# Four groups of first loads with a wait for each engine, and the zeroing of carried tiles moved behind the first rows of the feed-forward stage

## The diff under test

The loads of the delta stage signal on four semaphores instead of one: the first two windows of x (`early_loaded`), Wq/Wk/Wv (`wide_loaded`), the narrow weights Wdec, Wb and Wmix (`narrow_loaded`), and the rest (`weights`). Wo is issued later than before, just ahead of the tables, and Wdec ahead of Wb and Wmix. GpSimd's first copies wait for x alone. TensorE waits for the wide weights before its first projection, for three folds (those made from the narrow weights) before the second, and for the rest before `averages` of window 0. VectorE zeroes tiles before it waits for any load. ScalarE first does an `activation` with Tanh on a spare one-column tile, and waits for `weights` before it evicts the first projections.

In the feed-forward stage GpSimd zeroes the carried tiles in its first `tables_in`, after the first `rows_in` and `carry_x`; TensorE waits for them at its first `scores` and ScalarE at its first `v_ahead`.

```diff
+        spare = sb("spare", [P, 1])
+        early_loaded, wide_loaded, narrow_loaded = fsem("early_loaded"), fsem("wide_loaded"), fsem("narrow_loaded")
-        N_WEIGHTS = 15 + B
+        N_WEIGHTS = 8 + 1
@@ TensorE, delta stage
-            pe.wait_ge(folded, 5)
-            pe.wait_ge(zeroed, N_ZEROED)
...
                     pe.wait_ge(*bank_for_projections(fb_read, fbm_read, w, b))
+                    if w == 0 and b == 0:
+                        pe.wait_ge(wide_loaded, 16 * 3)
...
                     pe.wait_ge(*bank_for_projections(fc_read, fcm_read, w, 2 * b))
+                    if w == 0 and b == 0:
+                        pe.wait_ge(folded, 3)
...
             def averages(w, g):
+                if w == 0:
+                    pe.wait_ge(folded, 5)
+                    pe.wait_ge(zeroed, N_ZEROED)
@@ VectorE, delta stage
-            dve.wait_ge(weights, 16 * N_WEIGHTS)
-
+            dve.memset(wgate[:], 0.0).then_inc(gathered, 1)
+            for g in range(2):
+                dve.memset(gate[g][:], 0.0).then_inc(zeroed, 1)
+            for b in range(B):
+                dve.memset(St[b][:], 0.0).then_inc(zeroed, 1)
+            dve.wait_ge(narrow_loaded, 16 * 3)
+            dve.wait_ge(gathered, 1)
             dve.tensor_copy(wdecw...)
+            dve.tensor_copy(wgate[:, :, 0:AH], wmix[:]).then_inc(folded, 1)
+            dve.tensor_copy(wgate[:, :, BETA_AT:BETA_AT + AH], wbeta[:]).then_inc(folded, 1)
+            dve.wait_ge(weights, 16 * N_WEIGHTS)
             dve.tensor_scalar(woA...)
             dve.tensor_scalar(mhalf[:], mbias[:], 0.5, None, ALU.mult).then_inc(folded, 1)
-            (the same memsets and copies, which stood here)
@@ ScalarE, delta stage
-            act.wait_ge(folded, 5)
-            act.wait_ge(zeroed, N_ZEROED)
+            act.activation(spare[:], nhalf[:, 0:1], ACT.Tanh)
...
             def projected(w, g, b):
                 act.wait_ge(*fb_full(w, b))
+                if isinstance(w, int) and w == 0 and b == 0:
+                    act.wait_ge(weights, 16 * N_WEIGHTS)
+                    act.wait_ge(zeroed, N_ZEROED)
...
             def averages(w, g):
+                if isinstance(w, int) and w == 0:
+                    act.wait_ge(folded, 5)
@@ GpSimd, delta stage
-            pool.wait_ge(weights, 16 * N_WEIGHTS)
+            pool.wait_ge(early_loaded, 16 * B)
             pool.wait_ge(zeroed, N_ZEROED)
...
             def averages(w, g):
+                if isinstance(w, int) and w == 0:
+                    pool.wait_ge(weights, 16 * N_WEIGHTS)
@@ SyncE, delta stage: the order of the loads
+            x, two windows of each batch          -> early_loaded
+            Wq, Wk, Wv                            -> wide_loaded
+            Wdec, Wb, Wmix                        -> narrow_loaded
+            rms_w (2), conv_q/k/v, conv_mix, mix_bias, Wo, tables -> weights
@@ TensorE, feed-forward stage
-        pe.wait_ge(carries_zero, 6)
         pe.wait_ge(t["loaded0"], 16 * N_FRONT)
...
         def scores(l, w, b, part):
+            if isinstance(w, int) and (l, w, b, part) == (0, 0, 0, 0):
+                pe.wait_ge(carries_zero, 3 * B)
@@ ScalarE, feed-forward stage
         def v_ahead(l, w, b):
+            if isinstance(w, int) and (l, w, b) == (0, 0, 0):
+                act.wait_ge(carries_zero, 3 * B)
@@ GpSimd, feed-forward stage
         def tables_in(l, w, b):
             n = n_of(l, w, b)
+            if isinstance(w, int) and (l, w, b) == (0, 0, 0):
+                for c in range(B):
+                    pool.memset(yT[c][:, 0:1], 0.0).then_inc(carries_zero, 1)
+                    pool.memset(V[c][:, 0, :], 0.0).then_inc(carries_zero, 1)
+                    pool.memset(kT[c][:, :, 0, :], 0.0).then_inc(carries_zero, 1)
+                pool.wait_ge(carries_zero, 3 * B)
...
-        for b in range(B):
-            pool.memset(yT[b][:, 0:1], 0.0).then_inc(carries_zero, 1)
-            pool.memset(V[b][:, 0, :], 0.0).then_inc(carries_zero, 1)
-            pool.memset(kT[b][:, :, 0, :], 0.0).then_inc(carries_zero, 1)
-        pool.wait_ge(carries_zero, 3 * B)
         pool.wait_ge(t["loaded0"], 16 * N_FRONT)
```

More of the change, by code:

```diff
@@ L540, in _ @@
             dve.tensor_scalar(mhalf[:], mbias[:], 0.5, None, ALU.mult).then_inc(folded, 1)
[L541 to L546, removed]
-            for b in range(B):
-                dve.memset(St[b][:], 0.0).then_inc(zeroed, 1)
             dve.wait_ge(zeroed, N_ZEROED)
@@ L980, in rows, with load @@
                 return t.rearrange("b (w p) d -> b p w d", p=P)[b]
-            def load(out, src):
-                sp.dma_start(out, src, allow_slow_non_contiguous=True).then_inc(weights, 16)
+            def load(out, src, loaded=weights):
+                sp.dma_start(out, src, allow_slow_non_contiguous=True).then_inc(loaded, 16)
             x_sb = X[:].rearrange("p (b w d) -> p b w d", b=B, w=NW)
             for b in range(B):
-                load(x_sb[:, b, 0:EARLY], rows(a["x"], b)[:, 0:EARLY])
+                load(x_sb[:, b, 0:EARLY], rows(a["x"], b)[:, 0:EARLY], early_loaded)
             for i, name in enumerate(("Wq", "Wk", "Wv")):
-                load(wA[:, :, i * D:(i + 1) * D], a[name].rearrange("(k p) n -> p k n", p=P))
-            for tile, name in ((wbeta, "Wb"), (wmix, "Wmix"), (wdec, "Wdec"), (woA, "Wo")):
-                load(tile[:], a[name].rearrange("(k p) n -> p k n", p=P))
+                load(wA[:, :, i * D:(i + 1) * D], a[name].rearrange("(k p) n -> p k n", p=P), wide_loaded)
+            for tile, name in ((wdec, "Wdec"), (wbeta, "Wb"), (wmix, "Wmix")):
+                load(tile[:], a[name].rearrange("(k p) n -> p k n", p=P), narrow_loaded)
             for e in range(2):
@@ L997, in _ @@
             load(mbias[:], a["mix_bias"].rearrange("(p o) -> p o", o=1))
+            load(woA[:], a["Wo"].rearrange("(k p) n -> p k n", p=P))
             load(tables[:], a["tables"].rearrange("p (i k) -> p i k", k=P))
```

## What the kernel has to compute

```python
def _L0_attn_ref(x, Wq, Wk, Wv, conv_q, conv_k, conv_v, Wb, Wdec, Wmix, conv_mix, mix_bias, rms_w, Wo):
    q = silu(silu(short_conv(x @ Wq, conv_q)))      # causal, 4 taps, x is 2 x 2048 x 256
    k = silu(silu(short_conv(x @ Wk, conv_k)))
    v = silu(short_conv(x @ Wv, conv_v))
    beta, gamma = sigmoid(x @ Wb), sigmoid(x @ Wdec)
    mix = sigmoid(silu(short_conv(x @ Wmix, conv_mix)) + mix_bias)
    o_d, S = delta_rule_chunkwise(q, k, v, beta)    # 4 heads of 64, state carried along the sequence
    ema, _ = ema_rule(v, gamma)                     # s = gamma*s + (1-gamma)*v
    o = rms_norm((1 - mix) * o_d + mix * ema, rms_w)
    return o.reshape(b, l, 256) @ Wo

def _layer(x, ...):                                 # twice
    h = shift_token(x)                              # second half of the features comes from the row before
    q, k, v = split(h @ wqkv)                       # 8 heads of 64
    q, k = rotary_xpos(l2norm(q) * qs, l2norm(k) * ks)
    x = x + local_attention(q, k, v) @ wo           # windows of 128, each looks at itself and the one before
    h = layernorm(shift_token(x)) * lg + lb
    a, g = split(h @ w1 + b1)
    return x + (a * gelu(g)) @ w2 + b2

x = layernorm(x + _L0_attn_ref(x, ...))
x = layernorm(x + _L0_ffn_ref(x, ...))
```

## Where the time went without the edit

| | us |
|---|---|
| median of 3 runs | 2279.6 |
| lowest, highest | 2276.52, 2280.38 |
| the profiled execution's own time | 2278.76 |
| its span in the trace | 2276.9 |
| busy: TensorE matmul / VectorE / ScalarE / GpSimd | 2071.2 / 1670.9 / 1274.2 / 1179.9 |
| delta stage, up to the last write of its normed rows | 0 to about 738 |
| feed-forward stage | from about 738 to the end |

### Its profile

The page is one execution under the profiler, slowest core; times in us unless marked ns, Lnnn a source line. Parts: engine busy times, 40 slices in busy tenths (PEclk is TensorE's granted clock), DMA queues, the critical chain, the costliest instruction groups (busy, mean ns, idle before and its releaser), DMA issues.

```text
span 2276.9 us, 60782 instructions
## 1 busy us (share of the span) xinstructions
PE 2071.2 (91%) x19232; PEld 1649.7 (72%) x19232; DVE 1670.9 (73%) x5114; ACT 1274.2 (56%) x3406; POOL 1179.9 (52%) x1767
## 2 busy tenths in 40 slices
PE   4899999999976799999999999999999999999997
PEld 4688887888865477777777777777677777777775
DVE  3798999989984467667676767677777777777774
ACT  3566665666641356555565556565555555555552
POOL 1446455454552554545454554555565655556562
PEclk9899999999987799999999999999999999999998
DMA  3000000000003200000000000000000000000000
GB/s 103 1 6 8 8 6 10 6 6 11 6 33 108 78 2 0 0 0 0 0 0 0 0 0 0 0 2 11 15 9 13 10 9 14 9 14 9 11 12 10
DMA packets 33481, 30.69 MB, mean 13 GB/s; under 512 B 10382, under 2 KB 32228, under 8 KB 33380
## 3 DMA queue, kind: packets, MB, share of 16 engines
q1 hardware_dynamic: 33380, 29.32, 4.1%
HBM read 20.92 MB, written 8.39 MB: 13 GB/s over the span
## 4 chain that ended last, share of the span: by engine, by line
PE 50%; ACT 5%; issue 5%; DVE 4%; POOL 2%; DVEq 1%; ACTq 0%; POOLq 0%
PE f_H L1333 13%; PE f_H L1345 8%; PE f_F L1214 6%; PE f_F L1215 6%; ACT L1623 3%; PE f_O L1276 3%; PE f_T L1262 3%; PE f_O L1290 3%; PE f_F L1224 2%; PE f_S L1249 2%; ACT f_E L1623 2%; PE f_H L1336 1%; PE f_H L1320 1%; POOL f_rstd L1748 1%; DVE f_E L1445 1%
## 5 line engine op out<-in xcount | busy, mean ns | idle before, releaser
L1431 DVE CUSTOM_DVE_ANT_0 f_masked<-r_mask,f_S 128x192 f32<-128x192 f32 x512 | 154.6, 348 | 151.7 <-PE f_S L1249 151.7
L1623 ACT ACTIVATE f_E<-f_masked,f_nmax 128x192 f32<-128x192 f32 x512 | 227.9, 447 | 25.1 <-DVE f_nmax L1431 17.7
L1445 DVE TENSOR_SCALAR f_E<-f_E,f_rsum 128x192 f32<-128x192 f32 x512 | 213.1, 457 | 9.1
L1700 POOL TENSOR_TENSOR f_rn<-f_rf,r_nhalf 128x8 f32<-128x8 f32 x128 | 214.0, 1672 | 10.7
L1739 POOL COPY f_V<-f_V 128x512 f32<-128x512 f32 x64 | 39.2, 613 | 300.0 <-PE f_O L1290 300.0
L1706 POOL TENSOR_TENSOR f_rot<-f_rc,f_rs 128x512 f32<-128x512 f32 x128 | 162.8, 1272 | 51.1 <-DVE f_rs L1417 51.1
L1333 PEld LDWEIGHTS f_H<-f_zT,f_w 128*128 128x128 f32 x1280 | 158.2, 196 | 33.2 <-DVE f_zT L1491 16.2
L1452 DVE COPY f_ET<-f_T 128x384 f32<-128x384 f32 x256 | 140.5, 549 | 56.3 <-PE f_T L1262 53.2
L1333 PEld LDWEIGHTS f_H<-f_zT,r_w 128*128 128x128 f32 x1280 | 154.8, 192 | 30.7 <-issue 15.3
L1582 ACT ACTIVATE f_sq<-f_F 128x512 f32<-128x512 f32 x128 | 76.4, 597 | 176.5 <-PE f_F L1215 176.5
L1333 PE MATMUL f_H<-f_zT,f_w 128*128 128x128 f32 x1280 | 159.3, 281 | 3.3 <-DVE r_uT L1501 1.7
(11 more groups left out here) (238 smaller groups left out, 5922.4 us busy)
## 6 DMA issues: line engine op xcount, KB each, us to landing
x_norm<-r_X SPq DMA_DIRECT2D x32, 128.0 KB, 1.7
f_xn<-x_norm SPq DMA_DIRECT2D x32, 128.0 KB, 2.0
out_dram<-f_y SPq DMA_DIRECT2D x32, 128.0 KB, 1.7
r_X<-in_x_dram SPq DMA_DIRECT2D x2, 1792.0 KB, 11.3
r_rope<-in_rope_dram SPq DMA_DIRECT2D x1, 2048.0 KB
r_wqkv<-in_wqkv_dram SPq DMA_DIRECT2D x1, 1536.0 KB
f_wqkv<-in_wqkv_dram SPq DMA_DIRECT2D x1, 1536.0 KB
r_w<-in_w_dram SPq DMA_DIRECT2D x1, 1364.0 KB
```

Of the source, the lines that this page charges most:

```text
L1431: low = dve.tensor_tensor_reduce(masked[g % 2][:, j, :], mask[:, window, j, :], S[j][:, (g % 2) * BAND:(g % 2 + 1) * BAND], 1.0, 3e38, ALU ...
L1445: share = dve.tensor_scalar(E[g % 2][:, j, :], E[g % 2][:, j, :], rsum[:, h:h + 1], None, ALU.mult)
L1623: e = act.activation(E[g % 2][:, j, :], masked[g % 2][:, j, :], ACT.Exp, scale=-1.0, bias=nmax[:, h:h + 1], accum_out=psum_e[:, h:h + 1])
L1700: pool.tensor_tensor(rn[:, part, :], rf[:, part, :], nhalf[:, 0:FH], ALU.pow).then_inc(rn_ready.sem, 1)
```

## Forecast, written ahead of the run

The prediction took uncovered waits at two stage starts as the kernel's own time, with some 1500 us TensorE-bound. It summed 2279.6 - 9 - 2.2 = 2268.4 us, range 2263 to 2274.5.

## On the chip

The edit saved 0.54% of the run time.

The changed kernel takes 2267.64 us, the median of 4 runs (2266.38 to 2267.78), beside 2279.17 us for the kernel before (2276.52 to 2280.38, 4 runs). The ratio is 0.9946 with a 95% interval of 0.9934 to 0.9958: 0.54% or 11.5 us less. In a second comparison the same kernel had 2267.31 us (5 runs) against 2279.61 us (15 runs), ratio 0.9952 [0.9939, 0.9966]. The profiled execution took 2266.38 us, with a span of 2264.6 us; the span before was 2276.9 us, so the spans differ by 12.3 us. The mean granted clock is 0.978, before 0.977, and each engine's busy time is within 4 us of what it was. So the work hardly changed; what changed is how long the engines wait.

The account below looks back on a forecast made before the run.

Parts of the forecast that it names:

- The start: Delta stage start: first evictions begin at about 14 us instead of 23.87, about 10 us less, net 9 us.
- The cold projection: Delta stage start: TensorE idles about 3 to 5 us, next projection may take 3.62 instead of 1.95, up to 1.7 us back.
- The zeroing: Feed-forward stage start: zeroing from 739.83 to 741.99 no longer stands ahead of the first copy of rows, 2.2 us less.
- nothing comes back: Feed-forward stage start: memsets run while TensorE makes the longer first projections, so the 2.2 us saved stay saved.
- The way to a slower end: Granted clock falls longer, or a throttled stretch moves onto dense matmuls: 8 us, twice that about 2284 us; chance of slower 0.02.

## Review

### Why the prediction was right, and where its terms were off

**The outcome and its main cause.** I predicted 2268.4 us, with a range of 2263 to 2274.5; measured were 2267.64 us against 2279.17 us before, a ratio of 0.9946 [0.9934, 0.9958]. The main cause is the start of the delta stage: with the new load groups, waits and early zeroing there, and the feed-forward stage left as it was, the kernel took 2266.3 us and, in a second comparison, 2267.56 us, as little as the whole change. ScalarE's first eviction of a projection (its read of what TensorE has made) starts at 14.61 us instead of 23.87, and the stage ends some 10 us earlier.

**How much of the hit is luck.** The sum was 9 us for the start and 2.2 for the zeroing, 11.2 together, and 11.5 were measured. But the first part alone gave about 11 to 13 us (ratio 0.995 in both comparisons; the medians differ by 13.0 and 12.0 us), and the second on top of it nothing that could be seen. One term was too small and the other too large by about the same.

**The start, predicted 10 us and 9 net.** The reasoning was that everything stood behind the last of 17 loads and that afterwards only ScalarE's wait for the last group would remain, at about 14 us. The trace shows it: 4.09 us idle on ScalarE, ended by the tables at 14.61. One wait that sends the first copies back behind all loads put the eviction at 20.27 us and the time at 2272.9 us. So about 5.3 us are overlap with the loads, and 3.6 us of the eviction's advance are zeroing, folding and the table load taken off the path. Over the three profiled executions with the old start (the delta stage's last write at 736.47 to 739.28) and the five in which the first copies wait for x alone (726.68 to 728.32) the mean difference is 10.2 us. My net 9 was 1.2 us too low.

**The cold projection, predicted up to 1.7 us back.** I expected the second group of first projections to run at the slow pace after TensorE had idled for about 3 to 5 us. TensorE idled for 2.54 us before its next matmul (17.36), and the group took 1.95 us, as before. The price came elsewhere. At the end of the second window's projections the granted clock was at its low level of 1.2 GHz in the changed kernel, where it had been at the full level before. The rows of the stretches show both, first the kernel before, then the changed one:

```profile
46.00:51.20 5.20, 2.25 (x17) 1.71 (x15) 3.13 (x7) 3.76 (x14) 1.00 (x1) 1.00 0.00 0
```

```profile
38.00:43.00 5.00, 2.57 (x10) 1.71 (x8) 1.64 (x4) 2.38 (x8) 1.01 (x1) 0.50 0.00 0
```

VectorE's first convolution and its step that turns beta stand on either side of that stretch, again first in the kernel before:

```profile
34.39 0.48 DVE L570 SCALAR_TENSOR_TENSOR a_conv<-a_pre,a_cw,a_conv 128x256 f32<-128x256 f32 x1 [18.09 <-ACT a_prem L721]
...
51.18 0.16 DVE L613 TENSOR_SCALAR a_beta<-a_FC 128x4 f32<-128x4 f32 x1 [2.03 <-PE a_FC L421]
```

```profile
24.71 0.48 DVE L577 SCALAR_TENSOR_TENSOR a_conv<-a_pre,a_cw,a_conv 128x256 f32<-128x256 f32 x1 [9.61 <-ACT a_prem L728]
...
42.97 0.16 DVE L620 TENSOR_SCALAR a_beta<-a_FC 128x4 f32<-128x4 f32 x1 [3.36 <-PE a_FC L428]
```

The lead falls from 9.7 us to 8.2, and it stayed at about 8.2 until 686 us. While the stage drained it moved again, down to 6.4 us and up to 10.1. The clock of the last stretch of that goes with the rise: from 718 to 728 us it was 0.67 before and 0.96 in the matching ten microseconds after. In sum a loss of some 1.5 us and a gain of 1.9 us cancelled. I named the mechanism and put it in the wrong place and on one side only.

**The zeroing, predicted 2.2 us with nothing back.** At its place it is right: from the last write of the delta stage to the first matmul of the next stage 3.00 us pass instead of 5.18, 2.18 us less, and nothing there waits for the memsets. The step that failed is "nothing comes back". Beside the kernel with the new start alone, on the same chip, the whole change was only 0.25 us faster (2267.31 against 2267.56 us), and over nine runs each there is no difference. In the profiled executions the last stretch, from the last copy of rows to the end, took 72.5 to 72.9 us with both parts and 71.3 to 71.4 with the new start alone: the same matmuls of the last windows meet a granted clock of 0.81 instead of 0.91. Whether the zeroing brings this about is open. The kernel before with the new zeroing alone took 71.7 us there, and the kernel before with one more wait on VectorE, without the new zeroing, 72.6. Put alone into the old kernel the new zeroing lowered the median by 1.6 us, ratio 0.9995 [0.9986, 1.0004], which is not resolved.

**A term that the sum had not.** From the first to the last copy of rows in the feed-forward stage the changed kernel takes 1461.81 us, the one before 1463.79, in code that is the same but for the moved zeroing and its waits in the first window. Every second step of the first layer takes 22.96 us instead of 23.07, because VectorE begins 0.12 us sooner after TensorE's scores. One additional, idle wait at the head of VectorE's stream in the kernel before brought the same 22.96 us, without any earlier load. The new start adds one wait to VectorE's stream as well; that it acts by where the later instructions lie is the likely reading and was not tested. Of the 12.3 us by which the spans differ, some 2.0 are this side effect, and the 1.8 us lost in the last stretch are nearly its equal.

**The early Tanh on ScalarE's spare tile was not needed.** Without it the kernel took 2265.44 us (4 runs), the eviction stood at 14.54 us, and the table load (ScalarE's load of its function tables) ran at 4.46 us, long before its use. In the kernel before it had begun at 17.93 us, only after TensorE's result was there, and stood on the path; up to that point ScalarE's stream lost nothing but the two waits at its head, which leaves these as what had held it. The Trainium skill (ScalarE: Activation LUTs, What ACT_TABLE_LOAD costs) gives 1283 ns for the load and about 1380 ns more for a drain at every switch to a different set. The load of 1.28 us agrees. The drain does not show: at the first load of the kernel before, ScalarE's next instruction started 1.30 us after it (17.93 to 19.23 us), and at the 125 later loads of that trace, between Exp and Gelu, a median of 1.46 us lies between the end of the instruction before the load and the start of the one after it.

**The way to a slower end** was a longer low clock. The clock did move, by 1 to 2 us at three places and with both signs, and its mean stayed at 0.978 beside 0.977.

### What to carry to other kernels

Where one semaphore counts all first loads, look at what the very last one holds up: here a table that is first read at 57.36 us in the changed kernel had held up the copies, transposes and projections. Splitting the count and taking the zeroing out from behind it gave 10 us, without making any load faster. (The changed order of two loads, Wo and Wdec, was not tried apart from it.) After such a split read which wait is the new last one; here the evictions need only the convolution weights but still wait for the tables (4.09 us); what a group of its own for those weights would give was not tried. A saving of 2 us at one place of a kernel of 2270 us can be real there and still not reach the end; if it matters, compare the same stretches of work in several traces, with and without it.

### What the runs showed of the hardware

- One wait more at the head of VectorE's stream shortened every second step of a later loop of the same code (from about 850 to 1460 us) by 0.11 us, 22.96 instead of 23.07 us. Over the loop the two profiled executions differ by 2.1 us, and that would pass for the effect of any edit that adds an instruction.
- Three profiled kernels whose delta stages are the same but for one idle wait ended it at 736.47, 737.46 and 739.28 us: 2.8 us of scatter in a stage whose work is the same, more than the 2.2 us that the zeroing was to give. The granted clock was at its low level for 59.5, 61.5 and 68.3 us of the stage, in the same order. In the executions with the new start that order does not hold (63.1 us low with the last write at 726.68, 59.6 with 727.38), so the cause of the scatter stays open.
- The hidden projection of the last two windows (36 matmuls) took 5.84 and 6.65 us in one profiled execution and 6.71 and 7.23 us in another, with a granted clock of 0.91 and 0.81 in the ten microseconds that hold most of the first of them.
- In the last stretch of the kernel (about 450 matmuls in the trace) TensorE was busy for 53.5 to 54.0 us at a mean granted clock of 0.90 and for 55.1 to 55.2 us at 0.89, and the stretch took 71.1 to 71.7 or 72.5 to 72.9 us accordingly.
